# Expert outputs scattered with addition into one sum per token, in place of two rows per token that are summed later

**Trace summary.** How to read it: one execution, slowest core, us unless ns; L and a number is a source line. 1 busy time by engine, 2 the same in 40 slices (tenths; PEclk the granted TensorE clock), 3 DMA queues, 4 the chain that set the end, 5 groups by cost and what they waited for, 6 DMA issues and landing times.

```text
span 978.8 us, 25944 instructions
## 1 busy us (share of the span) xinstructions
PE 890.5 (91%) x6851; PEld 781.2 (80%) x6851; DVE 722.9 (74%) x2523; ACT 693.5 (71%) x1358; POOL 631.6 (65%) x813
## 2 busy tenths in 40 slices
PE   6999999999999999997425999999999999999864
PEld 2678878878788788876415999999999999999821
DVE  2378888899998888898732677777777676777646
ACT  3777787777787877775214777777787778778536
POOL 2445677787787777786452666666666666576647
PEclk9999999999999999999756999999999999999977
DMA  4001232121111110111685311111111111111085
GB/s 135 12 11 34 87 94 64 56 93 56 49 56 49 53 39 28 37 45 45 226 314 152 125 49 51 49 47 49 49 49 48 46 49 49 44 50 50 17 319 196
DMA packets 54156, 75.20 MB, mean 77 GB/s; under 512 B 11103, under 2 KB 32865, under 8 KB 53376
## 3 DMA queue, kind: packets, MB, share of 16 engines
q1 hardware_dynamic: 42784, 54.87, 17.6%
q0 software_dynamic: 8672, 16.93, 4.9%
q10 hardware_dynamic: 2560, 1.75, 0.6%
HBM read 47.09 MB, written 27.41 MB: 76 GB/s over the span
## 4 chain that ended last, share of the span: by engine, by line
PE 71%; POOL 10%; issue 7%; DVE 7%; DMA 3%; ACT 1%; POOLq 0%; SPq 0%; DVEq 0%; ACTq 0%
PE pA L1698 11%; PE pR L1698 11%; PE pA L1442 9%; PE pB L1706 5%; PE pY L1706 5%; PE pY L1556 3%; POOL slots_scratch L594 3%; PE pB L1602 3%; POOL chosen_scratch L636 2%; PE pB L1468 2%; PE pA L1457 2%; PE pY L1575 2%; PE pY L1524 2%; PE pY L1592 2%; PE pR L1540 2%
## 5 line engine op out<-in xcount | busy, mean ns | idle before, releaser
L636 POOL DMA_INDIRECT chosen_scratch<-yo,got_id x143 | 146.8, 1027 | 93.8 <-issue 87.9
L938 ACT ACTIVATE stage<-w_sb 128x1024 f32 x143 | 151.2, 1057 | 55.3 <-issue 37.9
L594 POOL DMA_INDIRECT slots_scratch<-xrow,send_at x128 | 148.0, 1156 | 36.0 <-issue 32.9
L1334 DVE TENSOR_TENSOR hidT<-pR,sil 128x512 f32<-128x512 f32 x143 | 98.9, 692 | 85.1 <-ACT sil L933 61.3
L1698 PE MATMUL pA<-xsT,stage 128*128 128x128 f32 x1144 | 152.3, 276 | 0.4 <-ACT xsT L922 0.4
L1698 PE MATMUL pR<-xsT,stage 128*128 128x128 f32 x1144 | 152.0, 276 | 0.0
L1698 PEld LDWEIGHTS pA<-xsT,stage 128*128 128x128 f32 x1144 | 140.3, 193 | 0.7 <-ACT xsT L922 0.7
L1698 PEld LDWEIGHTS pR<-xsT,stage 128*128 128x128 f32 x1144 | 139.9, 193 | 0.0
L1442 PE MATMUL pA<-xn,taps 128*128 128x512 f32 x256 | 129.7, 593 | 1.0 <-DVE taps L972 1.0
L626 POOL TENSOR_TENSOR ers<-eve,neg_half 128x1 f32<-128x1 f32 x143 | 81.6, 571 | 52.4 <-DVE eve L1346 50.3
L933 ACT ACTIVATE sil<-pA 128x512 f32<-128x512 f32 x143 | 85.3, 597 | 27.6 <-PE pA L1698 25.9
(11 more groups left out here) (191 smaller groups left out, 2027.1 us busy)
## 6 DMA issues: line engine op xcount, KB each, us to landing
got<-slots_scratch SPq DMA_DIRECT2D x143, 65.0 KB, 1.9
w_sb<-chosen_scratch SPq DMA_DIRECT2D x16, 512.0 KB, 5.4
w_sb<-in_w_dram SPq DMA_DIRECT2D x1, 6144.0 KB, 17.8
xin<-in_x_dram SPq DMA_DIRECT2D x16, 256.0 KB, 3.4
xr<-in_x_dram SPq DMA_DIRECT2D x16, 256.0 KB, 2.9
x_scratch<-x SPq DMA_DIRECT2D x16, 256.0 KB, 3.2
w_sb<-in_w_dram SPq DMA_DIRECT2D x4, 1024.0 KB, 7.9
fx<-x_scratch SPq DMA_DIRECT2D x1, 4096.0 KB, 15.0
```

Of the source, the lines that this page charges most:

```text
L594: eng.indirect_dma_start(slots_d, bass.IndirectOffsetOnAxis(ap=send_at[:, s % 2, k, t:t + 1], axis=0), xrow[:, s % 2, k, t, :], None).then ...
L636: eng.indirect_dma_start(chosen_d, bass.IndirectOffsetOnAxis(ap=got_id[:, j % NGOT:j % NGOT + 1], axis=0), yo[:, q, :], None, bounds_check ...
L938: eng.activation(stage[:, j % NSTAGE, :, :].rearrange("p k f -> p (k f)"), w13_sb[:, bass.ds(e, 1), :, :].rearrange("p o k f -> p (o k f)" ...
L1334: eng.tensor_tensor(hidT[:, p, :], pR[:, p, :], sil[:, p, :], ALU.mult).then_inc(hid_ready, 1)
```

**Starting point.**

| what | value |
|---|---|
| time, median of 3 runs | 981.55 us (979.55 to 984.62) |
| the profiled execution's own time | 980.64 us |
| span of the profile | 978.8 us |
| PE (TensorE matmul) busy | 890.5 us, 91% |
| DVE (VectorE) busy | 722.9 us, 74% |
| ACT (ScalarE) busy | 693.5 us, 71% |
| POOL (GpSimd) busy | 631.6 us, 65% |
| chain that ended last, by engine | PE 71%, POOL 10%, issue 7%, DVE 7%, DMA 3% |

**Reference program.**

```python
vals, idx = jax.lax.top_k(probs, K)            # K = 2 experts of 16 for each token
w = vals / vals.sum(axis=-1, keepdims=True)
...
for ei in range(e):
    h = jax.nn.silu(xf @ W1[ei]) * (xf @ W3[ei])
    y = h @ W2[ei]
    mu = y.mean(axis=-1, keepdims=True)
    var = ((y - mu) ** 2).mean(axis=-1, keepdims=True)
    y = (y - mu) * jax.lax.rsqrt(var + EPS) * gamma[ei] + beta[ei]
    out = out + combine[:, ei:ei + 1] * y      # combine: w at the two chosen experts, else 0
...
x = x + _layernorm(ffn(_layernorm(x)))
```

**Patch.**

`chosen_scratch` becomes `sums_scratch` with one row per token. It is filled with zeros by four DMAs in stage 1. The scatter adds into it instead of overwriting, both choices of a token go to the same row, and each scatter waits for the landing of the one before it (the first for the zeros). Stage 3 loads one row per token, half of the bytes, into `w13_sb[:, g, 0, :]`; the sums on TensorE (`pair_sum`) and VectorE are gone, and statistics and normalisation read the loaded rows in SBUF instead of PSUM.

```diff
-    chosen_d = nc.dram_tensor("chosen_scratch", [2 * NTOKENS, D], fp32).ap()
+    sums_d = nc.dram_tensor("sums_scratch", [NTOKENS, D], fp32).ap()
...
-        cv = chosen_d.rearrange("(k g p t) d -> g p k (t d)", p=P, t=NT4, k=2)
-        sum_bank = lambda g: w13_sb[:, 0, 0, :] if g == 0 else (pA, pB, pR, pY)[g % 8 // 2][:, g % 2, :]
+        cv = sums_d.rearrange("(g p t) d -> g p (t d)", p=P, t=NT4)
+        sum_of = lambda g: w13_sb[:, g, 0, :]
...
+            def zero_sums(q):
+                eng.dma_start(sums_d.rearrange("(p q k) d -> q p k d", p=P, q=4)[q, :, :, :],
+                              blank[:, 0:D].rearrange("p (o d) -> p o d", o=1).broadcast_to([P, NTOKENS // P // 4, D])).then_inc(sums_zeroed, 16)
...
             store_x1(6)
+            zero_sums(0)
...
             store_x1(9)
+            zero_sums(3)
...
-                eng.dma_start(w13_sb[:, g, :, :], cv[g, :, :, :]).then_inc(f_loaded[g % 4], 16)
+                eng.dma_start(w13_sb[:, g, 0, :], cv[g, :, :]).then_inc(f_loaded[g % 4], 16)
...
                 eng.wait_ge(yo_ready, j + 1)
                 eng.wait_ge(id_ready, j + 1)
+                if j == 0:
+                    eng.wait_ge(sums_zeroed, 16 * 4)
+                else:
+                    eng.wait_ge(stored[(j - 1) % 4], 16 * ((j - 1) // 4 + 1))
                 eng.sem_inc(pool_passed, 1)
-                eng.indirect_dma_start(chosen_d, bass.IndirectOffsetOnAxis(ap=got_id[:, j % NGOT:j % NGOT + 1], axis=0), yo[:, q, :], None,
-                                       bounds_check=2 * NTOKENS - 1, oob_is_err=False).then_inc(stored[q], 16)
+                eng.indirect_dma_start(sums_d, bass.IndirectOffsetOnAxis(ap=got_id[:, j % NGOT:j % NGOT + 1], axis=0), yo[:, q, :], None,
+                                       bounds_check=NTOKENS - 1, oob_is_err=False, compute_op=ALU.add).then_inc(stored[q], 16)
...
-                    if h == 0:
-                        eng.wait_ge(f_o_dve, 1)
-                    else:
-                        eng.wait_ge(f_sum, PARTS[h][0] + q)
+                    g = PARTS[h][0] + q
+                    eng.wait_ge(f_loaded[g % 4], 16 * (g // 4 + 1))
                     for t in range(NT4):
-                        eng.bn_stats(fst[:, h % 2, q * NT4 + t, :], sum_bank(PARTS[h][0] + q)[:, tile(t)]).then_inc(f_moments, 1)
+                        eng.bn_stats(fst[:, h % 2, q * NT4 + t, :], sum_of(PARTS[h][0] + q)[:, tile(t)]).then_inc(f_moments, 1)
...
-            eng.wait_ge(f_loaded[0], 16)
-            eng.tensor_tensor(w13_sb[:, 0, 0, :], w13_sb[:, 0, 0, :], w13_sb[:, 0, 1, :], ALU.add).then_inc(f_o_dve, 1)
...
-            def pair_sum(g):
-                eng.wait_ge(f_loaded[g % 4], 16 * (g // 4 + 1))
-                wait_past(eng, f_n, g - 7)
-                for k in range(2):
-                    i = eng.matmul(sum_bank(g), ident[:, :], w13_sb[:, g, k, :], start=k == 0, stop=k == 1)
-                i.then_inc(f_sum, 1)
-
-            for g in range(1, NG):
-                pair_sum(g)
...
-    d['token_id'] = (4 * r[:, None, None] + (_np.arange(NS * 4) // 4 * 512 + _np.arange(NS * 4) % 4)[None, None] + tokens * _np.arange(2)[None, :, None]).astype(_np.float32)
+    d['token_id'] = (4 * r[:, None, None] + (_np.arange(NS * 4) // 4 * 512 + _np.arange(NS * 4) % 4)[None, None] + _np.zeros((1, 2, 1))).astype(_np.float32)
```

More of the change, by code:

```diff
@@ L349, in sandwich @@
         f_o_dve = sem("f_o_dve")
+        sums_zeroed = sem("sums_zeroed")
         f_stored = sem("f_stored")
@@ L432, in _ @@
             store_x1(7)
+            zero_sums(1)
             load_x(13)
@@ L435, in _ @@
             store_x1(8)
+            zero_sums(2)
             load_x(14)
@@ L489, in _ @@
                     eng.wait_ge(f_loaded[g % 4], 16 * (g // 4))
-                eng.dma_start(w13_sb[:, g, :, :], cv[g, :, :, :]).then_inc(f_loaded[g % 4], 16)
+                eng.dma_start(w13_sb[:, g, 0, :], cv[g, :, :]).then_inc(f_loaded[g % 4], 16)
             for g in range(NG):
                 if g in DVE_ADDS:
-                    eng.wait_ge(f_o_dve, DVE_ADDS.index(g) + 2)
+                    eng.wait_ge(f_o_dve, DVE_ADDS.index(g) + 1)
                 else:
@@ L956, in last_norm @@
                     if h >= 3:
-                        eng.wait_ge(f_o_dve, min(h - 1, len(DVE_ADDS) + 1))
+                        eng.wait_ge(f_o_dve, min(h - 2, len(DVE_ADDS)))
                 for q in range(PARTS[h][1]):
@@ L960, in last_norm @@
                         c = slice(q * NT4 + t, q * NT4 + t + 1)
-                        i = eng.activation(fn[:, h % 2, q, t, :], sum_bank(PARTS[h][0] + q)[:, tile(t)], ACT.Identity, bias=fshift[:, h % 2, c], scale=frs[:, h % 2, c])
+                        i = eng.activation(fn[:, h % 2, q, t, :], sum_of(PARTS[h][0] + q)[:, tile(t)], ACT.Identity, bias=fshift[:, h % 2, c], scale=frs[:, h % 2, c])
                     i.then_inc(f_n, 1)
```

**After the run.** Run time went up by 21.3%.

The changed kernel takes 1190.2 us (median of 8 runs, 1186.8 to 1192.1) against 981.2 us (median of 8) before: ratio 1.2126, 95% interval 1.2106 to 1.2146. It is slower by 209 us, outside the predicted range.

The account below looks back on a forecast made before the run. The prediction took GpSimd's chain of scatters, each waiting for the last landing, to set the pace instead of TensorE: 981.5 + 74 for the slots - 4 at the end = about 1050 us, 8 in 10 between 985 and 1120.

Parts of the forecast that it names:

- what would set the pace: Stage 2 slots: GpSimd's chain of scatters at 3.3 us each replaces TensorE's 2.78 us, +74 us over 143 scatters.
- the gap after a landing: GpSimd's time from one scatter's landing to the next start: 0.30 to 0.63 us, likeliest about 0.45.
- 0.45 for fetching the old rows: Extra landing time because an addition must fetch the row it adds to; bounds nothing to 1.4 us, priced by no row.
- third of a passage: Basis of the 0.45 us fetch: a third of the 1.4 us passage, which is 2.4 less GpSimd's own 1.03.
- a distance of up to 4.4 us: Upper bound of the cycle between scatters in stage 2; the lower was 2.7 us, the likeliest 3.3.
- upper bound of 0.63 us: Usual gap before GpSimd can start the next scatter, taken as the longest; the shortest was 0.30 us, store behind store.
- forecast 5: Stage 3: with half the bytes and no sums, third-group statistics end near 939 instead of 944.4 us, about -5 us.
- over 1 as forecast: End of stage 2: the last scatter's landing comes over 1 us later.
- zeroing 4 MB: Stage 1: filling the table with zeros while DMA is idle costs nothing.
- The prediction's way to 977 us: Fetch hidden and gap 0.30 give a 2.7 us cycle, under TensorE's 2.78; only the end changes. Chance of faster: 0.10.

**Why the prediction failed in size and was right in direction.**

The prediction was 1050 us, between 985 and 1120; the changed kernel took 1190 us, up from 981.

- **Right: what would set the pace.** It said that TensorE's 2.78 us a slot would give way to a chain from one scatter to the next: landing, preparing, next scatter. That is the main cause of the loss. 132 of 143 scatters waited for the landing of the one before, the time from the first scatter to the last grew by 212.9 us and the whole span by 208.0 (the rest came to -4.9), and TensorE was busy 418 of 580 us where it had been busy without a break. With plain writes and no wait the kernel took 977.2 us; with the wait and plain writes 1089.1 (profiled run); with the addition and no wait, to separate rows, 1026.6; with that addition and a wait for the scatter two before, 1035.2. The wait for the last landing is the larger part, and it also makes the addition dearer: +47 us without the wait, +102 us on top of it (607.1 - 504.6).

- **Wrong: the gap after a landing.** The prediction took 0.45 us between a landing and the next start, from distances of 0.30 and 0.63 us in the trace of the kernel before. The changed kernel's chain of waits shows 0.93 us: 0.22 for the queue to pass the wait and the instructions behind it, and 0.71 more until the scatter starts. The old distances ran from the end of GpSimd's last instruction, while the queue was already preparing the next scatter: ahead of the scatter of 703.99 us in the kernel before, the queue's last instruction starts at 703.24 and GpSimd's own ends only at 703.36. Behind a landing all of it lies in the open. (0.93 - 0.45) x 142 = 68 us.

- **Wrong: the landing, by GpSimd's part of it.** The prediction took 2.4 us plus 0.45 for fetching the old rows, 2.85 in all, and left GpSimd's own part at 1.03 us without a reason. The mean landing was 3.31 us. GpSimd takes 1.59 us to issue a scatter that adds, and the first packet goes out 2.16 us after the start instead of 1.61 (medians of 100 scatters, changed kernel against wait with plain writes). The packets, 144 where the plain scatter makes 32, then take 0.81 us instead of 0.31. These 0.5 us more are near the 0.45 of the prediction; as no row stood behind its third of a passage, that was luck. (The 2.4 us was a median that also counted the 16 loads of stage 3; the scatters alone have 2.3.) (3.31 - 2.85) x 142 = 65 us. With the gap this makes 133 of the 140 us by which the forecast was short, and some longer gaps (0.96 in the mean) make another 4.

- **Wrong: the range.** The prediction itself named a distance of up to 4.4 us from one scatter to the next, which makes 981.5 + 143 x 1.62 - 4 = 1209 us, and then closed its range at 1120. The measured 4.28 us lay inside its own bounds, though by luck: the gap was above its upper bound of 0.63 us, the fetch far below its 1.4. No row priced the addition, and the range had to say so.

- **Right: the rest.** Stage 3 came out 5.2 us shorter (forecast 5): half the bytes are loaded and VectorE no longer waits for TensorE's sums; what each of these is worth was not measured. From the last scatter to the first load it took 0.5 us longer, not over 1 as forecast. The first scatter starts at 536.5 us against 536.7: zeroing 4 MB cost nothing. The prediction's way to 977 us was a chain of scatters hidden below TensorE's pace; the time came out only with the chain gone, 977.2 us in the kernel without wait and addition.

The Trainium skill, "DMA: Bandwidth & Descriptors", section "Anatomy of one DMA — SWDGE (gpsimd) path", puts the fixed part of a DMA issued from GpSimd at about 2.0 us, whatever its size, and data at 436 GB/s. By that a scatter of 65 KB would take 2.0 + 0.15 us, an estimate. The plain scatter comes near it (2.3 us median); the adding one doesn't, with 2.7 us for an addition of no rows and 3.3 us for 128. The measurement decides.

The same page of the Trainium skill, section "Rules for kernel authors", says that an addition reads its destination and writes it later, that a write of another DMA in between is lost, and that one has to wait for the earlier DMA's semaphore. That is why the wait was there at all; no run here adds to shared rows without it.

**What to carry to other kernels.**

A dependence from one DMA to the next turns latency into throughput: price it as issue, the rest of the landing, and the preparation that can no longer be hidden (here 1.6 + 1.7 + 0.9 us), and compare that sum with the present pace of one step before anything else. Two rows per token with the sum at the end cost 5 us once; one row per token cost 1.5 us in each of 143 slots. If scatters must be ordered, order them two apart where the rows allow it: in this kernel that brought the time from 1190 to 1035 us, though with two rows per token and half of the sum left out. Even so it stayed 54 us above the kernel before: with 1.59 us to issue, GpSimd's own loop of 3.1 us a slot is longer than TensorE's 2.78.

**What the runs showed of the hardware.**

- An indirect scatter of 128 rows with addition takes GpSimd 1.59 us to issue against 1.03 us for a plain one, makes 144 packets against 32 (queue 0: 24688 against 8672 in all, a difference of 112 for each of 143), and lands after 3.3 against 2.3 us.
- From a landing to the next scatter's start GpSimd needs 0.93 us if its queue has waited for the landing.
- An addition whose 128 rows are all out of bounds still takes 2.7 us and 144 packets.
- From a plain scatter's start the packets run from 1.61 to 1.92 us and it lands after 2.3 us; with addition they run from 2.16 to 2.97 us and it lands after 3.3 us.
- In the kernel with the wait and plain writes, landings of about 3 us and more came with instruction fetches on another queue (30 of 31, against one of 103 short ones). In the kernel before, 24 of 29 scatters with such a fetch landed short, so the cause stays open.
